# GpSimd left with mask arguments only, ScalarE and VectorE work regrouped around the router's waits, and the tiles' split of the preceding rows moved behind the second gelu and product

## The chip, the cores and the metric

The kernel runs on one core of a Trainium2 chip. TensorE (PE in the rows), ScalarE (ACT), VectorE (DVE) and GpSimd (POOL) each work through a list of instructions of their own, in order, and meet at semaphores; SyncE (SP) issues most of the DMAs. The metric is the time of one execution on the device in microseconds (us), lower is better.

## The reference, cut to what matters

128 x 64 tokens of 128 channels. A bidirectional decay scan over the 64 tokens of each row mixes in a context `v`, and then a routed feed-forward net with 12 experts (two for each token) and a shared one is added. Both stand behind a layer norm.

```python
def _birwkv(r, k, v, w, u):              # k = v = ctx, r = layernorm(x)
    ek = jnp.exp(k)
    Af, Bf = _wkv_scan(ek, v, ew)        # decayed sums of ek*v and of ek, forwards
    Ab, Bb = ...                         # and backwards
    cur = jnp.exp(uc + k)
    wkv = (Af + Ab + cur * v) / (Bf + Bb + cur)
    return sigmoid(r) * wkv
...
x = x + birwkv(layernorm(x), ctx, ctx, w, u)
xf = layernorm(x)                        # 8192 tokens
ys = geglu(xf @ Ws1 + bs1) @ Ws2 + bs2   # shared net
logits = (xf @ Wr + br) / TAU            # 12 experts
top_w, top_idx = softmax(top2(logits))
yE = geglu(xf @ We1[e] + be1[e]) @ We2[e] + be2[e]
x = x + ys + sum over the two experts of top_w * yE
```

## The kernel before

The 8192 tokens are 8 groups `g` of 1024; groups 0 to 3 are the first half, 4 to 7 the second. The engines' lists are written out by hand and nothing reorders them; every operation bears the number of its helper's line.

**Start.** The decay scan is a product with a 64x64 matrix for each channel, `mix` = exp(gaps * w). It is made in NM = 16 steps `i`: an argument `arg` (line 1000 on VectorE for even `i`, line 1469 on GpSimd for odd `i`; the rows call the tile `hid`), a matrix product (line 542), and an exp on ScalarE (line 748). Between arguments VectorE takes the layer norm's statistics (`stats`, line 1025) of groups 0 to 3. `variance` (lines 1033 to 1042), two ScalarE steps `guess` (755, 757) and `scaling` (1049 to 1057) turn them into `lnscale` and `lnbias`. `exps` (764) makes ek = exp(ctx) for a quarter `k` of a half, and `ekv` makes ek*v for it: quarters 0 and 1 on GpSimd (line 1451), 2 and 3 on VectorE (line 1070). `normed1` (1063) and `sigmoids` (769), or `straight` (780), make exp(-layernorm(x)), the sigmoid's part `ex`.

**Channel blocks.** `sums(b)` on TensorE (line 564, 64 small products) makes numerator and denominator for 16 channels; b = 0 to 7 is the first half, 8 to 15 the second. Block `b` needs one of three PSUM pairs and so `quotient(b-3)`. Then, for each block: `den(b)` (1076), `reciprocal(b)` on ScalarE (791, 793), `quotient(b)` (1084, 1087, 1090), `add(b)` (1506 on GpSimd for b < 8, 1095 on VectorE from 8 on).

**Router.** For each group: `normed(g)` (809, 8 instructions) and `high(g)` (822) on ScalarE, `low(g)` (1102) on VectorE, `turnx(g,h)` (576) on TensorE and `outx(g,h)` (833) on ScalarE, twice, `router(g)` (593 to 595), `logits`, `best`, `which` (1108 to 1136), `prefix(g)` (601 to 607), `assign(g)` (1143 to 1158), the exp of `weigh(g)` on ScalarE (841) and its four small VectorE steps (1166 to 1171). Then GpSimd's `dispatch(g)` scatters the group's rows with 16 indirect DMAs (line 1526); `rows` has two buffers, so `high(g)` waits until the scatters of `dispatch(g-2)` have landed. Blocks 8 to 15 run between the router steps of groups 0 to 3. Groups 4 to 7 run with the shared net in between.

**Tiles.** 75 tiles, in 5 rounds of W = 15: 13 of 256 rows and, at c = 7 and 14, two half tiles of 128 rows, so 65 full and 10 half ones. For a tile TensorE does three `tile_up` of six products (lines 696 to 698; k = 0, 1, 2), and between the second and third the `tile_down` (713 to 716) of the tile two before. ScalarE does gelu `k` (953), VectorE the product `k` (1407, `ex<-`). The result's rows are split into two halves in f16: `tile_high` on ScalarE (943) and `tile_low` on VectorE (1396). `outy` (1386) weighs the output of `tile_down` for the tile two before, and GpSimd scatters it (1535). `tile_down(t)` waits for `tile_low(t)` and for `outy(t-1)`; `tile_up(t, k)` waits for the product `k` of tile t-1; `tile_low(t)` waits for `tile_high(t)`.

After the tiles two groups of the shared net are left, and the outputs are read back from DRAM, added and stored.

Of the kernel before, what the change touches and what calls it, by code (L numbers as in the profile page):

```python
# [24 lines left out]
def xattn_ffn_kernel(nc, x, ctx_in, w, u, Ws1, bs1, Ws2, bs2, We1, be1, We2, be2, Wr, br, out):  # L25
# [32 lines left out]
    with ExitStack() as ctx:  # L58
# [157 lines left out]
        ekvp_done = sem("ekvp_done")  # L216
# [214 lines left out]
        with nc.Block() as block:  # L431
            @block.sync
            def _(sp):
# [16 lines left out]
                for k in range(HALF):  # L450

                    if k < 2:
                        sp.wait_ge(ekvp_done, k + 1)
                    else:
                        sp.wait_ge(ekvd_done, k - 1)
                    sp.dma_start(ct[:, k * J:(k + 1) * J, :], cg_d[HALF + k, :, :, :]).then_inc(c_in[k], 16)
# [74 lines left out]
            def _(pe):  # L531
# [14 lines left out]
                def sums(b):  # L546
# [4 lines left out]
                    if b == 0:  # L551
                        pe.wait_ge(ekvp_done, 2)
                        pe.wait_ge(ekvd_done, 2)
                    if b == HB:
                        pe.wait_ge(ekvd_done, 2 + HALF)
# [187 lines left out]
            def _(act):  # L743
# [109 lines left out]
                for i in range(NM):  # L853
                    mixes(i)
                    if i in (7, 9, 11, 13):
                        exps(0, (i - 7) // 2)
                    if i == 12:
                        guess(0)
# [22 lines left out]
                straight(1, 20, 26)  # L881
                weigh(0)
                guess(3)
                normed(1)
                high(1)
                straight(1, 26, 29)
                outx(1, 0)
                straight(1, 29, TH)
                outx(1, 1)
                weigh(1)  # L890
                reciprocal(8)
                reciprocal(9)
                normed(2)
                reciprocal(10)
                high(2)
                outx(2, 0)
                outx(2, 1)
                reciprocal(11)
# [47 lines left out]
                def tile(i, c, expert, first, last):  # L946
                    t, e = W * i + c, expert[c]
                    for k in range(KR):
# [6 lines left out]
                        if k == 0 and not (first and c == 0):  # L955
# [12 lines left out]
            def _(dve):  # L968
# [8 lines left out]
                def mixing():  # L977
# [14 lines left out]
                    for i in range(0, NM, 2):  # L992
                        if i in (6, 8, 10, 12):
                            stats((i - 6) // 2)
                        if i == 12:
                            variance(0, 0, TH)

# [265 lines left out]
                mixing()  # L1263
                scaling(0, 0, TH, 0, -1.0)
                ekv(0, 2)
                normed1(0)
                ekv(0, 3)
# [23 lines left out]
                for k in range(1, HALF):  # L1291
                    stats(k, 1)
                logits(0)
                best(0)
                which(0)
                variance(3, J, TH)
                assign(0)
                weigh(0)
                scaling(3, J, TH, 0, 1.0)
                low(1)  # L1300
                logits(1)
                best(1)
                which(1)
                assign(1)
                weigh(1)
                den(8)
                den(9)
                quotient(8)
                add(8)
                den(10)  # L1310
                quotient(9)
                add(9)
                low(2)
# [5 lines left out]
                den(11)  # L1319
                assign(2)  # L1320
                weigh(2)
                den(12)
                quotient(11)
                add(11)
                quotient(12)
# [247 lines left out]
```

## Time and profile before

| | us |
|---|---|
| median of 3 runs | 561.19 (559.27 to 561.35) |
| the profiled execution, its own time | 561.26 |
| its span | 559.5 |
| busy: PE, DVE, ACT, POOL | 427.0, 419.2, 311.2, 321.9 |
| chain that ended last | PE 53%, DVE 20%, POOL 8%, issue 8%, ACT 7%, DMA 3% |

The profiled execution's own time lies 0.1 us over the median, and 1.8 us over its span, so a microsecond in the rows is one in the metric. No engine is busy for more than 76% of the span, since the kernel is a row of stages with different limits: the start up to 34 us, blocks 0 to 7 up to 73, router and blocks 8 to 15 up to 165, groups 4 to 7 up to 273, tiles from 279 to 519, and the end. The table is to be read by stage.

### The profile page before, as it was taken

Reading aid. Unit: us, or ns where it says so; the run is one execution under the profiler, and the core shown is the slowest. Engines: PE = TensorE matmul, PEld = TensorE weight load, DVE = VectorE, ACT = ScalarE, POOL = GpSimd, SP = SyncE. Lnnn points to the kernel's source line nnn. Section 1 sums busy time; section 2 is a strip of 40 time slices with the busy share of each in tenths; the row PEclk is TensorE's granted clock in tenths of the full one; section 3 lists DMA queues with packets and bytes.
Section 4 is the critical chain, followed back from the end, with each engine's and each line's share of the span. In section 5 each row is a group of like instructions: output and inputs, shape, how many; then the busy total and the mean of one; then the engine's idle time right before and its main releaser. Section 6 shows DMA issues by size and latency. Waiting matters only on the chain.

```text
span 559.5 us, 15409 instructions
## 1 busy us (share of the span) xinstructions
PE 427.0 (76%) x4714; PEld 344.6 (62%) x4714; DVE 419.2 (75%) x1116; ACT 311.2 (56%) x571; POOL 321.9 (58%) x317
## 2 busy tenths in 40 slices
PE   6589407448535677594989999999999999998940
PEld 2278407438413454362778888888888888987630
DVE  6879987387597765676467878778787877877397
ACT  3493665564328658570266666666666666665200
POOL 5802300777776677876427557665665766557370
PEclk9789856658557796896999999999999999999995
DMA  8950031321242545519334454544454433211599
GB/s 218 280 140 2 2 96 39 92 83 58 92 137 85 150 138 171 161 60 144 71 64 96 87 84 92 86 96 80 93 72 79 76 77 85 50 36 38 220 398 284
DMA packets 111549, 61.77 MB, mean 110 GB/s; under 512 B 63475, under 2 KB 104657, under 8 KB 110448
## 3 DMA queue, kind: packets, MB, share of 16 engines
q1 hardware_dynamic: 102896, 43.85, 32.8%
q0 software_dynamic: 8576, 16.93, 10.5%
q8 instruction: 44, 0.72, 0.6%
q14 instruction: 33, 0.27, 0.2%
HBM read 24.53 MB, written 23.63 MB: 86 GB/s over the span
## 4 chain that ended last, share of the span: by engine, by line
PE 53%; DVE 20%; POOL 8%; issue 8%; ACT 7%; DMA 3%; SPq 1%; ACTq 0%; DVEq 0%
POOL sorted_rows L1526 8%; PE p_cy L714 6%; PE p_cy L713 5%; PE p_cy L715 4%; DVE stat L1025 3%; PE p_nd L696 3%; PE p_ga L696 3%; PE p_nd L698 3%; PE p_ga L698 3%; PE p_nd L697 3%; PE p_ga L697 3%; DMA sorted_rows<-rows,slot 2%; PE p_nd L564 2%; PE p_cy L696 2%; PE p_xT L576 2%
## 5 line engine op out<-in xcount | busy, mean ns | idle before, releaser
L1535 POOL DMA_INDIRECT expert_out<-dens,ct x140 | 149.4, 1067 | 99.1 <-issue 68.5
L1526 POOL DMA_INDIRECT sorted_rows<-rows,slot x128 | 131.5, 1027 | 67.2 <-issue 45.1
L953 ACT ACTIVATE xn<-p_nd,vcol 128x256 f32<-128x256 f32 (+1 forms) x150 | 67.7, 452 | 56.6 <-PE p_nd L698 54.5
L1407 DVE SCALAR_TENSOR_TENSOR ex<-p_ga,vup,xn 128x256 f32<-128x256 f32 (+1 forms) x150 | 69.4, 463 | 19.4 <-ACT xn L953 16.1
L714 PE MATMUL p_cy<-region,rows 128*128 x420 | 82.8, 221 | 0.1
L715 PE MATMUL p_cy<-region,rows 128*128 x420 | 82.0, 219 | 0.0
L713 PE MATMUL p_cy<-region,rows 128*128 x420 | 80.6, 220 | 1.7 <-DVE dens L1386 1.7
L1396 DVE SCALAR_TENSOR_TENSOR rows<-ex,rows 128x768 f16<-128x768 f32 (+1 forms) x75 | 68.0, 906 | 17.3 <-ACT rows L943 14.8
L943 ACT ACTIVATE rows<-ex 128x768 f16<-128x768 f32 (+1 forms) x75 | 59.9, 799 | 7.0 <-DVE ex L1407 5.0
L576 PE MATMUL p_xT<-identh,rows 128*128 128x128 f16 x128 | 16.1, 304 | 59.7 <-DVE rows L1102 54.9
L576 PEld LDWEIGHTS p_xT<-identh,rows 128*128 128x128 f16 x128 | 12.6, 139 | 65.9 <-DVE rows L1102 58.1
L953 ACT ACTIVATE xn<-p_cy,vcol 128x256 f32<-128x256 f32 (+1 forms) x75 | 34.5, 460 | 24.6 <-PE p_cy L698 22.6
L714 PEld LDWEIGHTS p_cy<-region,rows 128*128 128x128 f16 x420 | 40.8, 97 | 5.6 <-issue 0.3
L1407 DVE SCALAR_TENSOR_TENSOR ex<-p_rt,vup,xn 128x256 f32<-128x256 f32 (+1 forms) x75 | 34.8, 464 | 12.3 <-ACT xn L953 5.8
L713 PEld LDWEIGHTS p_cy<-region,rows 128*128 128x128 f16 x420 | 40.9, 97 | 4.9 <-issue 2.0
L715 PEld LDWEIGHTS p_cy<-region,rows 128*128 128x128 f16 x420 | 41.2, 98 | 0.0
L1386 DVE TENSOR_TENSOR dens<-p_cy,ct 128x256 f32<-128x256 f32 (+1 forms) x75 | 29.7, 396 | 2.8 <-PE p_cy L716 2.1
L1506 POOL TENSOR_TENSOR acc<-acc,rcp 128x512 f32<-128x512 f32 x8 | 10.7, 1337 | 36.2 <-DVE rcp L1090 36.2
L716 PE MATMUL p_cy<-b2s,ones 128*128 x140 | 31.2, 223 | 0.0
L809 ACT ACTIVATE xn<-acc,lnbias,lnscale 128x128 f32<-128x128 f32 x64 | 25.5, 480 | 8.2 <-DVE lnbias L1057 8.2
L1025 DVE BATCH_NORM_STATS2 stat<-acc 128x6 f32<-128x128 f32 x128 | 25.8, 275 | 1.4 <-POOL acc L1506 1.4
L311 ACT ACTIVATE gl<-p_ga,vcol 128x512 f32<-128x512 f32 x16 | 11.0, 687 | 27.2 <-PE p_ga L334 18.7
(332 smaller groups left out, 1279.5 us busy)
## 6 DMA issues: line engine op xcount, KB each, us to landing
region<-expert_out SPq DMA_DIRECT2D x8, 1024.0 KB, 11.9
acc<-in_x_dram SPq DMA_DIRECT2D x8, 512.0 KB, 6.7
ct<-in_ctx_dram SPq DMA_DIRECT2D x8, 512.0 KB, 7.2
rows<-rows SPq DMA_DIRECT2D x8, 512.0 KB, 3.8
out_dram<-acc SPq DMA_DIRECT2D x8, 512.0 KB, 4.8
wst<-in_L_ffn_We_dram SPq DMA_DIRECT2D x6, 384.0 KB, 4.0
region<-in_L_ffn_We_dram SPq DMA_DIRECT2D x6, 384.0 KB, 3.9
expert_out<-dens,ct POOLq DMA_INDIRECT x140, 2.4
```

Source lines behind the costliest of these rows:

```text
L576: ins = nc.tensor.transpose(p_xT[:, l, j * P:(j + 1) * P], rows[:, k, h * JH + j, 0, l * (C // 2):(l + 1) * (C // 2)].bitcast(F16), identh ...
L696: nc.tensor.matmul(to, wexp[:, 0, cols], xh, start=True, stop=False)
L713: nc.tensor.matmul(to, hh, wh, start=(k == 0), stop=False)
L714: nc.tensor.matmul(to, hh, wl, start=False, stop=False)
L715: nc.tensor.matmul(to, hl, wh, start=False, stop=False)
L943: nc.scalar.activation(thl[:, c % R, 0, :, 0:size(c)], thid[:, c % R, :, 0:size(c)], ACT.Copy, scale=DOWN).then_inc(thi_done, 1)
L953: nc.scalar.activation(tgl[:, k, 0:size(c)], p_tg[k][:, 0:size(c)], ACT.Gelu, scale=DOWN, bias=vcol[:, bass.ds(e * (2 * KR) + KR + k, 1)]) ...
L1025: ins = nc.vector.bn_stats(stat[:, g % HALF * J + j, :], acc[:, g * J + j, :])
L1396: nc.vector.scalar_tensor_tensor(thl[:, c % R, 1, :, 0:size(c)], thid[:, c % R, :, 0:size(c)], DOWN, thl[:, c % R, 0, :, 0:size(c)], ALU.m ...
L1407: nc.vector.scalar_tensor_tensor(thid[:, c % R, k, 0:size(c)], p_ta[k][:, 0:size(c)], vup[:, bass.ds(e * (2 * KR) + k, 1)], tgl[:, k, 0:si ...
L1526: pool.indirect_dma_start(out=sorted_d, out_offset=bass.IndirectOffsetOnAxis(ap=slot[:, k, j, m:m + 1], axis=0), in_=rows[:, k, j, m, :], ...
L1535: pool.indirect_dma_start(out=y_d, out_offset=bass.IndirectOffsetOnAxis(ap=tmeta[:, c, h, 1:2].bitcast(U32), axis=0), in_=tyo[:, c % R, h, ...
```

## The change

Three places are edited. (1) GpSimd's two `ekv` are gone; VectorE does all four quarters, behind `scaling(0)`. `variance(0)` moves from ahead of the argument of i = 12 to behind the last argument, and ScalarE's `guess(0)` from behind step 12 to behind step 14. The context loads of the second half and `sums(0)` wait for VectorE's `ekv` only. (2) Around groups 0 to 3 `guess(3)`, `variance(3)`, `scaling(3)`, the remaining `straight` steps and the `den`, `reciprocal`, `quotient` and `add` of blocks 8 to 15 change their places. (3) In a tile `tile_high` and `tile_low` of the preceding tile follow gelu and product 1 instead of 0.

```diff
-                    if k < 2:
-                        sp.wait_ge(ekvp_done, k + 1)
-                    else:
-                        sp.wait_ge(ekvd_done, k - 1)
+                    sp.wait_ge(ekvd_done, k + 1)
...
-                        pe.wait_ge(ekvp_done, 2)
-                        pe.wait_ge(ekvd_done, 2)
+                        pe.wait_ge(ekvd_done, HALF)
...
                     mixes(i)
+                    if i == 14:
+                        guess(0)
...
-                    if i == 12:
-                        guess(0)
...
                 outx(0, 1)
-                straight(1, 20, 26)
+                guess(3)
+                straight(1, 20, TH)
                 weigh(0)
-                guess(3)
                 normed(1)
                 high(1)
-                straight(1, 26, 29)
+                reciprocal(8)
                 outx(1, 0)
-                straight(1, 29, TH)
                 outx(1, 1)
+                reciprocal(9)
                 weigh(1)
-                reciprocal(8)
-                reciprocal(9)
+                reciprocal(10)
                 normed(2)
...
-                        if k == 0 and not (first and c == 0):
+                        if k == 1 and not (first and c == 0):
                             tile_high(i, c - 1)
...
-                        if i == 12:
-                            variance(0, 0, TH)
...
                 mixing()
+                variance(0, 0, TH)
                 scaling(0, 0, TH, 0, -1.0)
-                ekv(0, 2)
+                for k in range(HALF):
+                    ekv(0, k)
                 normed1(0)
-                ekv(0, 3)
                 normed1(1)
...
+                variance(3, J, TH)
                 logits(0)
                 best(0)
                 which(0)
-                variance(3, J, TH)
+                scaling(3, J, TH, 0, 1.0)
                 assign(0)
                 weigh(0)
-                scaling(3, J, TH, 0, 1.0)
+                den(8)
+                den(9)
                 low(1)
+                quotient(8)
+                add(8)
                 logits(1)
                 best(1)
                 which(1)
+                den(10)
                 assign(1)
                 weigh(1)
-                den(8)
-                den(9)
-                quotient(8)
-                add(8)
-                den(10)
...
-                        if k == 0 and not (first and c == 0):
+                        if k == 1 and not (first and c == 0):
                             tile_low(i, c - 1)
...
-                    if i == 11:
-                        ekv(0)
-                ekv(1)
```

For groups 2 and 3 the regrouping is alike: `den(b)` of a block stands between `which(g)` and `assign(g)`, the `quotient` and `add` of the block before it behind `weigh(g)`.

VectorE's list at the start, before: the six steps of `variance(0)` stand ahead of the last two arguments.

```order
L1000 TENSOR_TENSOR hid<-same,wu 128x512
L1025 BN_STATS stat<-acc 128x6 x8
L1033 TENSOR_TENSOR lns<-stat 128x32
L1034 TENSOR_TENSOR lns<-stat 128x32
L1035 TENSOR_TENSOR lns<-stat 128x32
L1037 SCALAR_TENSOR_TENSOR lns<-lns 128x32
L1040 TENSOR_TENSOR lns<-lns 128x32
L1042 TENSOR_SCALAR lns<-lns 128x32
L1000 TENSOR_TENSOR hid<-same,wu 128x512 x2
L1049 TENSOR_TENSOR lns<-lns 128x32
```

VectorE's list at the same place after it (the arguments are line 990 there, `variance` 1023 to 1032, `scaling` 1039 to 1047, `ekv` 1060).

```order
L1015 BN_STATS stat<-acc 128x6 x8
L990 TENSOR_TENSOR hid<-same,wu 128x512 x2
L1023 TENSOR_TENSOR lns<-stat 128x32
L1024 TENSOR_TENSOR lns<-stat 128x32
...
L1045 TENSOR_TENSOR lnscale<-lns 128x32
L1047 SCALAR_TENSOR_TENSOR lnbias<-lns,lnscale 128x32
L1060 TENSOR_TENSOR region<-region,ct 128x1024 x4
L1053 TENSOR_SCALAR ex<-acc,lnscale,lnbias 128x16x8 x16
```

The arguments now come in one piece, and four `ekv` stand in a row behind the scaling.

ScalarE's list around the router of groups 0 and 1, before (833 is `outx`, 841 `weigh`, 755 and 757 `guess(3)`, 780 `straight`).

```order
L833 ACTIVATE xT<-p_xT 128x1024
L780 ACTIVATE ex<-acc,lnbias,lnscale 128x16x8 x6
L841 ACTIVATE ediff<-diff 128x8
L755 ACTIVATE lns<-lns 128x24
L757 ACTIVATE lns<-lns 128x24
L809 ACTIVATE xn<-acc,lnbias,lnscale 128x128 x8
L822 ACTIVATE rows<-xn 128x8x128
```

The same place after it (828 is `outx`, 836 `weigh`, 750 and 752 `guess(3)`, 775 `straight`).

```order
L828 ACTIVATE xT<-p_xT 128x1024
L750 ACTIVATE lns<-lns 128x24
L752 ACTIVATE lns<-lns 128x24
L775 ACTIVATE ex<-acc,lnbias,lnscale 128x16x8 x12
L836 ACTIVATE ediff<-diff 128x8
L804 ACTIVATE xn<-acc,lnbias,lnscale 128x128 x8
L817 ACTIVATE rows<-xn 128x8x128
```

`guess(3)` has moved ahead of `weigh(0)`, and all twelve remaining `straight` steps between the two.

ScalarE's list in a full tile, before (953 is a gelu, 943 `tile_high`).

```order
L953 ACTIVATE xn<-p_cy,vcol 128x256
L943 ACTIVATE rows<-ex 128x768
L953 ISA
L953 ACTIVATE xn<-p_nd,vcol 128x256
```

The same after it (946 and 936).

```order
L946 ACTIVATE xn<-p_cy,vcol 128x256
L946 ISA
L946 ACTIVATE xn<-p_nd,vcol 128x256
L936 ACTIVATE rows<-ex 128x768
```

The split now stands behind gelu 1, and on VectorE in the same way behind product 1 and ahead of `outy`.

## Rows read from the trace of the kernel before

**Rows 1.** Busy time of each engine by stretch; columns as in the first line.

```profile
core 0: us, PE busy (x) PEld busy (x) DVE busy (x) ACT busy (x) POOL busy (x), PEclk, DMA share, GB/s
...
43.50:73.00 29.50, 18.52 (x321) 17.39 (x315) 28.39 (x70) 17.02 (x33) 8.96 (x7) 0.89 0.02 6
...
185.00:273.00 88.00, 60.13 (x428) 38.26 (x426) 57.51 (x202) 51.04 (x73) 67.20 (x64) 0.81 0.55 138
...
279.30:519.00 239.70, 233.48 (x2743) 203.51 (x2741) 188.00 (x375) 153.16 (x299) 147.44 (x138) 1.00 0.39 76
```

**Rows 2.** The timeline of the start: start, duration, engine, line, tiles [idle before].

```profile
15.93 2.36 POOL L1451 TENSOR_TENSOR region<-region,ct 128x1024 f32<-128x1024 f32 x1 [0.42 <-ACT region L764]
16.20 2.17 DVE L1033 TENSOR_TENSOR lns<-stat 128x32 f32<-128x32 f32 x1
...
20.28 2.35 DVE L1037 SCALAR_TENSOR_TENSOR lns<-lns 128x32 f32<-128x32 f32 x1
...
23.85 2.07 PE L542 MATMUL p_rt<-hid,gaps 128*128 128x512 f32 x2 [5.41 <-DVE hid L1000]
...
26.97 0.19 DVE L1049 TENSOR_TENSOR lns<-lns 128x32 f32<-128x32 f32 x1 [2.48 <-ACT lns L757]
...
32.52 3.79 PE L564 MATMUL p_nd<-region 64*64 64x64 f32 x64 [2.51 <-DVE region L1070]
```

**Rows 3.** The timeline of the router stage, and GpSimd's part of it.

```profile
78.28 4.62 DVE L1070 TENSOR_TENSOR region<-region,ct 128x1024 f32<-128x1024 f32 x4
...
88.30 2.41 ACT L780 ACTIVATE ex<-acc,lnbias,lnscale 128x128 f32<-128x128 f32 x6
...
95.31 0.17 DVE L1171 SCALAR_TENSOR_TENSOR rows<-wfirst,ediff 128x8 f32<-128x8 f32 x1
...
96.40 1.15 POOL L1526 DMA_INDIRECT sorted_rows<-rows,slot  x1 [22.05 <-DVE rows L1171]
...
136.85 1.32 POOL L1526 DMA_INDIRECT sorted_rows<-rows,slot  x1 [0.30 <-issue]
...
141.89 1.04 ACT L822 ACTIVATE rows<-xn 128x1024 f16<-128x1024 f32 x1
...
185.00 0.96 POOL L1526 DMA_INDIRECT sorted_rows<-rows,slot  x1 [5.10 <-issue]
```

**Rows 4.** The chain of work that ended last, one piece: start, duration, what.

```profile
161.03 0.70 DVE acc L1095
```

**Rows 5.** DMA issues by tile: KB each, median us from issue to landing.

```profile
sorted_rows<-rows,slot POOLq DMA_INDIRECT x128, 2.6
```

**Rows 6.** The timeline of the tiles: a start wait, a full tile, a half tile.

```profile
285.26 0.28 PE L696 MATMUL p_nd<-ct,region 128*128 128x256 f16 x1 [0.48 <-DVE ex L1407]
...
294.22 0.41 DVE L1386 TENSOR_TENSOR dens<-p_cy,ct 128x256 f32<-128x256 f32 x1
...
294.91 0.27 PE L698 MATMUL p_nd<-ct,region 128*128 128x256 f16 x1
...
295.21 0.84 ACT L943 ACTIVATE rows<-ex 128x768 f16<-128x768 f32 x1
...
295.35 0.22 PE L713 MATMUL p_cy<-region,rows 128*128 x1
...
295.96 0.46 ACT L953 ACTIVATE xn<-p_nd,vcol 128x256 f32<-128x256 f32 x1
...
296.08 0.96 DVE L1396 SCALAR_TENSOR_TENSOR rows<-ex,rows 128x768 f16<-128x768 f32 x1 [0.25 <-ACT rows L943]
...
298.49 0.22 PE L713 MATMUL p_cy<-region,rows 128*128 x1
...
300.09 0.48 DVE L1407 SCALAR_TENSOR_TENSOR ex<-p_ga,vup,xn 128x256 f32<-128x256 f32 x1
...
300.34 0.22 PE L696 MATMUL p_cy<-hid,region 128*128 128x128 f16 x1
...
301.39 0.23 PE L713 MATMUL p_cy<-region,rows 128*128 x1
```

More of the change, by code:

```diff
@@ L215, in xattn_ffn_kernel @@
         ek_done = sem("ek_done")
-        ekvp_done = sem("ekvp_done")
         ekvd_done = sem("ekvd_done")
@@ L551, in sums @@
                     if b == 0:
-                        pe.wait_ge(ekvp_done, 2)
-                        pe.wait_ge(ekvd_done, 2)
+                        pe.wait_ge(ekvd_done, HALF)
                     if b == HB:
-                        pe.wait_ge(ekvd_done, 2 + HALF)
+                        pe.wait_ge(ekvd_done, 2 * HALF)
                     if b >= 3:
@@ L880, in _ @@
                 outx(0, 1)
-                straight(1, 20, 26)
+                guess(3)
+                straight(1, 20, TH)
                 weigh(0)
-                guess(3)
                 normed(1)
                 high(1)
-                straight(1, 26, 29)
+                reciprocal(8)
                 outx(1, 0)
-                straight(1, 29, TH)
                 outx(1, 1)
+                reciprocal(9)
                 weigh(1)
-                reciprocal(8)
-                reciprocal(9)
+                reciprocal(10)
                 normed(2)
-                reciprocal(10)
                 high(2)
+                reciprocal(11)
                 outx(2, 0)
                 outx(2, 1)
-                reciprocal(11)
                 weigh(2)
@@ L1303, in _ @@
                 which(1)
+                den(10)
                 assign(1)
                 weigh(1)
-                den(8)
-                den(9)
-                quotient(8)
-                add(8)
-                den(10)
                 quotient(9)
                 add(9)
+                den(11)
                 low(2)
@@ L1318, in _ @@
                 which(2)
-                den(11)
+                den(12)
                 assign(2)
                 weigh(2)
-                den(12)
                 quotient(11)
                 add(11)
+                den(13)
                 quotient(12)
                 add(12)
-                den(13)
                 low(3)
@@ L1330, in _ @@
                 add(13)
+                den(14)
                 logits(3)
@@ L1333, in _ @@
                 which(3)
-                den(14)
+                den(15)
                 assign(3)
                 weigh(3)
-                den(15)
                 quotient(14)
@@ L1446, in behind @@
                     const(ins())
-                def ekv(k):
-                    pool.wait_ge(ek_done, k + 1)
-                    pool.wait_ge(c_in[k], 16)
-                    nc.gpsimd.tensor_tensor(ek[:, 0, k * J:(k + 1) * J, :], ek[:, 1, k * J:(k + 1) * J, :],
-                                            ct[:, k * J:(k + 1) * J, :], ALU.mult).then_inc(ekvp_done, 1)
                 nc.gpsimd.iota(apart[:, :], pattern=[[1, T_LEN]], base=0, channel_multiplier=-1,
```

## The prediction

> **What bounds the kernel now.** I read the profile by stage, first the busy times of the stretches, then the timeline where an engine that should set the pace stands idle, then the one piece of the chain of waits that joins two stages. Blocks 0 to 7 are VectorE's: from 43.5 to 73 us it is busy for 28.4 of 29.5 us [rows 1], so whatever comes earlier at the start of that stretch comes earlier at its end. From 96.4 us on GpSimd scatters without a break except one of 5.1 us at 185.0 [rows 3]; from 185 to 273 its busy 67.2 us and the 0.3 us between any two of its 64 scatters (19 us) fill the 88 us [rows 1]. In the tiles TensorE is busy for 233.5 of 239.7 us [rows 1], and a full tile takes it 3.14 us (295.35 to 298.49) [rows 6]. So there are three questions: what the start gives, what gives way ahead of the scatter at 185, and whether TensorE in the tiles is fed better or worse.
>
> **Start.** TensorE waits 5.41 us for the argument of i = 12, which stands on VectorE behind `variance(0)` [rows 2]. Those six steps on 32 columns are slow only here: the first takes 2.17 us and the fourth 2.35, and both end with one of GpSimd's 2.36 us `ekv`, while `scaling`'s step of the same size takes 0.19 at 26.97 [rows 2]. So the two engines got in each other's way, and the path held both.
> The Trainium skill, page "SBUF — State Buffer", section "SBUF: two separate sides", says that VectorE (with two SBUF inputs) and GpSimd share a pair of ports under an exclusive lock that is held for a whole instruction. The rows agree, 2.17 against 0.19. By that rule the one GpSimd argument left beside the new `variance(0)` can still hold one of its steps, for at most the argument's length, and my sum would stay, since the next paragraph has 1.5 us to spare there.
> Afterwards: arguments 12 and 14 come straight behind the statistics. The steps of the mask then run through at the pace that they had before 17 us, and step 15's exp ends near 23.5. With `variance(0)` over near 21.0 and `guess(0)` in ScalarE's list behind step 14 (22.5), `scaling(0)` starts at 23.0 instead of 26.97, a gain of 4.0. Its five steps of 0.2 take 1.05, so the `ekv` start at 24.05. Four of them in a row take VectorE 4.62 [rows 3]: they end at 28.7. `sums(0)` waits for the last, and started at 32.52 with the last `ekv` [rows 2]: 3.8 us earlier. That is what VectorE's two additional `ekv` leave of the 4.0 and of what stood between. The other inputs of `den(0)` to `den(2)` keep up: `normed1` (2 x 2.1 us) ends at 33, the sigmoids at 34, while `den(2)` waits for TensorE in any case. Cover: if the mask were late, `sums(b)` would wait for steps 2b+1 only, so nothing is lost there. SyncE's context loads now wait for `ekv` at 25 to 28.7; they are wanted above 60 us, and nothing behind them in its queue before 70. Term 1: **-3.8**, bounded by 0 (a mask held by DMA or GpSimd as before) and -5.4 (the whole idle time).
>
> **Router.** `variance(3)`, six steps on 24 columns of 0.16 us, ahead of `logits(0)` fills a wait of 0.6 for TensorE and costs 0.3; `scaling(3)` stands in the wait for `prefix(0)`. On ScalarE `weigh(0)` now stands behind twelve `straight` steps. Six take 2.41 [rows 3], twelve 4.8; they begin when `guess(3)` is over, at 90.1 on the old scale, and end at 94.9, where VectorE wanted `weigh(0)` half a us before its last step, which ran at 95.31 [rows 3]; I put it and so the first scatter (96.40) 0.4 later. `normed(1)` gains 1.4, `low(2)` could gain 5: blocks 8 to 15 no longer stand ahead of it. But `high(2)` and `high(3)` must wait for landed scatters. The last of `dispatch(1)` starts at 136.85 [rows 3] and lands 2.6 us later [rows 5], at 139.45; `high(3)` starts at 141.89 [rows 3]. With the 0.4 it can start at 139.85: a gain of 2.0, and no more, however well the rest goes. Behind it the list is as long as before, less one `den` of 0.6 that goes ahead of `logits(3)`. `add(15)` [rows 4] and everything up to the scatter at 185.0 therefore move by 2.0 + 0.6. The 32 scatters in between keep their pace and move by 3.8 - 0.4 only, so the break of 5.1 shrinks to 2.1 and doesn't close, and the whole gain reaches `dispatch(4)`. From there on both GpSimd's list and the chain through `high(g)` hang on that one start. Term 2: **-2.6**, bounded by +0.4 (no gain behind a late first scatter) and -4.0 (1.4 of `low(1)`, taken through all four groups).
>
> **Tiles.** In a full tile gate bank 1 is ready at 295.2 (294.91 + 0.27), but ScalarE does `tile_high` first (295.21, 0.84) and gelu 1 at 295.96 [rows 6]. With gelu 1 at 295.35, `tile_high` comes at 295.73, `tile_low` at 296.6 instead of 296.08, and `outy` ends at 297.9 where it ended at 297.77. Product 1 comes a full microsecond earlier, at 295.9. TensorE wants `tile_low` and `outy` at 298.49 [rows 6]: they are there 0.9 and 0.6 us ahead. So TensorE is not held in a full tile, and gains nothing where it never waits. It waits at two places. At 285.26 it waits 0.48 us for product 1 of the second tile [rows 6], behind the first `tile_low`. And at a half tile, the products of the preceding tile come too late: product 1 ends at 300.57, while twelve half-width matrix products stretch from 300.34 to 301.39 [rows 6], 1.05 us. A full-width product takes 0.11, from the four between 294.91 and 295.35, so twelve of half the width would need 0.66. There are 10 half tiles: 3.9 us at most. I take 2.5 of it and the 0.5. Term 3: **-3.0**, bounded by -7 (if TensorE's issue gets ahead everywhere by the earlier product 1, 0.05 us in each of 65 tiles more) and +6 (below). GpSimd's scatters (2 x 1.3 us a tile) keep up either way.
>
> **Sum.** 561.3 (the profiled execution's own time) - 3.8 - 2.6 - 3.0 = 551.9; against the median of 561.2 it is the same within 0.1. I forecast 552.
>
> **Rivals.**
> (A) The tiles give nothing: TensorE's loss at half tiles is its own issue of short products, not the wait. For it: the gap stays after the product is there. Then 561.3 - 6.4 = 554.9.
> (B) Slower: `outy`, the last thing that `tile_down` waits for, comes too close. Today in a full tile it ends at 294.63, 0.72 us ahead of the `tile_down` at 295.35 [rows 6]; I get 0.6. If TensorE needs more head start than that, every full tile pays. The nearest price is the 0.17 us by which it hesitates ahead of 301.39 in the half tile's neighbourhood; over 65 tiles that is 11 us, and with the start and router gains 561.3 - 6.4 + 11 = 565.9. It decides below a head start of about 0.5 us. Against it: product 1, which holds the issue today as closely as `outy` does, goes a microsecond earlier.
> (C) The router gives nothing: the first scatter is late by more, or `high(3)` waits on something that the list doesn't show. 561.3 - 3.8 - 3.0 = 554.5.
> (D) The start gives nothing, because the mask is held by GpSimd's arguments: with 1.0 us each in the rows, and two left, the step could cost 2. 561.3 - 1.8 - 5.6 = 553.9.
> (E) The change doesn't do what it says: `variance(0)` beside GpSimd's last argument is as slow as before and ends near 24. Then `scaling` is at 24.5, and 1.5 of term 1 goes: 553.4.
>
> **Chances and range.** My forecast (within 2 us) 0.45, A 0.15, C 0.10, D and E together 0.10, better than 549 (term 3 near its lower bound) 0.10, B with part or all of its price 0.10. A difference under 0.5% (2.8 us) is about what a measurement of this kernel can't tell from no change. Faster by more needs under 558.4: 0.86 in these cases, less A and B together in part, so 0.84; within 0.5% 0.10, slower 0.06. The range that leaves out 2 in 10 goes from 547.5 to 558.
>
> **What would show it.** Start: `variance(0)`'s steps at 0.2 us each but for one, no idle time over 1 us before TensorE's step 12, `sums(0)` near 28.7. Router: first scatter near 93.0, `high(3)` right behind the landing of `dispatch(1)`, `dispatch(4)` near 178.6 behind a break of about 2 us, the last scatter near 265.7. Tiles: full tiles at 3.14 us, the 239.7 us stretch near 236.7; the gap ahead of 285.26 gone. The forecast is wrong if `sums(0)` starts after 30, if the break at `dispatch(4)` stays at 5, or if a full tile takes over 3.2 us.

## The result, and the profile after

The changed kernel takes 554.52 us (median of 4 runs, 553.3 to 556.98) against 560.87 for the kernel before. The ratio is 0.9895, with an interval of 0.9851 to 0.9939: 6.35 us less, where 9.3 were forecast. The time is inside the forecast's range (547.5 to 558), but 2.5 us above the forecast itself. Most of the missing gain, 2.1 us, goes back to one step. A second set of runs gave 554.64, ratio 0.9873 (0.9842 to 0.9904). The profiled execution took 555.21 and its span is 553.1.

The start, in the timeline of the changed kernel (start, duration, engine, line, tiles, idle before):

```profile
18.64 0.21 DVE L1023 TENSOR_TENSOR lns<-stat 128x32 f32<-128x32 f32 x1
...
18.93 1.08 POOL L1454 TENSOR_TENSOR hid<-same,wu 128x512 f32<-128x512 f32 x1 [0.79 <-PE p_xT L538]
19.02 1.04 DVE L1027 SCALAR_TENSOR_TENSOR lns<-lns 128x32 f32<-128x32 f32 x1
...
21.06 1.10 PE L538 MATMUL p_rt<-hid,gaps 128*128 128x512 f32 x2 [0.29 <-ACT region L743]
...
23.24 0.19 DVE L1039 TENSOR_TENSOR lns<-lns 128x32 f32<-128x32 f32 x1 [2.62 <-ACT lns L752]
...
24.29 4.62 DVE L1060 TENSOR_TENSOR region<-region,ct 128x1024 f32<-128x1024 f32 x4
...
29.06 3.79 PE L559 MATMUL p_nd<-region 64*64 64x64 f32 x64 [6.05 <-DVE region L1060]
```

These answer to [rows 2]. The steps of `variance(0)` take 0.21 us, and one of them 1.04, until GpSimd's last argument ends. TensorE's idle 5.41 us inside the mask is gone; what it waits for now is the fourth `ekv`, 6.05 us at `sums(0)`, which starts at 29.06 instead of 32.52.

The router, GpSimd and VectorE around `low(1)`, around `high(2)` and `low(2)`, and around the start of `high(3)` and of `dispatch(4)` (1508 is the scatter, 1092 `low`, 1074 and 1077 two steps of `quotient`, 817 `high`):

```profile
93.12 1.15 POOL L1508 DMA_INDIRECT sorted_rows<-rows,slot  x1 [22.23 <-DVE rows L1161]
94.57 0.96 POOL L1508 DMA_INDIRECT sorted_rows<-rows,slot  x1 [0.30 <-issue]
95.68 1.23 DVE L1092 TENSOR_TENSOR rows<-xn,rows 128x1024 f16<-128x1024 f32 x1 [1.07 <-ACT rows L817]
95.84 1.90 POOL L1508 DMA_INDIRECT sorted_rows<-rows,slot  x1 [0.30 <-issue]
96.86 0.69 DVE L1074 TENSOR_TENSOR dens<-dens,rcp 128x512 f32<-128x512 f32 x1
...
116.40 1.06 ACT L817 ACTIVATE rows<-xn 128x1024 f16<-128x1024 f32 x1 [5.39 <-DMA sorted_rows<-rows,slot]
117.49 1.23 DVE L1092 TENSOR_TENSOR rows<-xn,rows 128x1024 f16<-128x1024 f32 x1 [5.81 <-ACT rows L817]
117.80 1.75 POOL L1508 DMA_INDIRECT sorted_rows<-rows,slot  x1 [0.30 <-issue]
...
135.83 1.23 POOL L1508 DMA_INDIRECT sorted_rows<-rows,slot  x1 [0.30 <-issue]
...
138.48 1.06 ACT L817 ACTIVATE rows<-xn 128x1024 f16<-128x1024 f32 x1 [3.66 <-DMA sorted_rows<-rows,slot]
...
181.68 0.96 POOL L1508 DMA_INDIRECT sorted_rows<-rows,slot  x1 [2.06 <-issue]
```

`high(3)` does what the forecast said: it now waits for a landing (3.66 us, releaser DMA) and starts 2.65 us after the last scatter of `dispatch(1)` starts. The break ahead of `dispatch(4)` is 2.06 us instead of 5.10 [rows 3]. But the last scatter of `dispatch(1)` starts at 135.83, only 1.0 earlier than in [rows 3] although the first is 3.3 earlier: some scatters take 1.90 and 1.75 us, where a plain one takes 0.96. GpSimd's 32 scatters of `dispatch(0)` and `(1)`, as one row, of the kernel before:

```profile
L1526 POOL DMA_INDIRECT sorted_rows<-rows,slot x32 | 32.3, 1010 | 31.5 <-DVE rows L1171 22.1 <-issue 9.5
```

and of the changed one (busy us, mean ns of one):

```profile
L1508 POOL DMA_INDIRECT sorted_rows<-rows,slot x32 | 34.5, 1078 | 31.7 <-DVE rows L1161 22.2 <-issue 9.4
```

The same work takes 2.2 us more. So `dispatch(4)` came at 181.68 and not at 178.6.

The tiles. From the first product of the fourth tile to that of the last `tile_down` but one, in windows, of the kernel before:

```profile
287.81:514.88 227.07, 224.15 (x2649) 196.27 (x2646) 181.25 (x362) 148.04 (x289) 144.48 (x135) 1.00 0.40 78
```

and of the changed one:

```profile
283.00:507.74 224.74, 221.97 (x2648) 197.22 (x2646) 184.81 (x363) 149.58 (x289) 153.20 (x135) 1.00 0.42 78
```

2.3 us less, with TensorE as full as before. Where, one group of each side shows: the `tile_down` products of line 713, over the same stretch, before,

```profile
L714 PE MATMUL p_cy<-region,rows 128*128 x405 | 79.6, 221 | 0.1
...
L713 PE MATMUL p_cy<-region,rows 128*128 x406 | 77.7, 220 | 1.0 <-DVE dens L1386 0.9
```

and after (708 and 709):

```profile
L709 PE MATMUL p_cy<-region,rows 128*128 x405 | 78.8, 221 | 0.1
...
L708 PE MATMUL p_cy<-region,rows 128*128 x405 | 76.8, 220 | 0.0
```

The little that TensorE lost at `tile_down` is gone (1.0 us of idle time put down to `outy`, and 1.7 of these groups' busy time). A half tile of the changed kernel looks like this:

```profile
342.20 0.22 PE L691 MATMUL p_cy<-hid,region 128*128 128x128 f16 x1
342.25 0.22 PE L692 MATMUL p_cy<-hid,region 128*128 128x128 f16 x1
...
342.56 0.23 PE L691 MATMUL p_nd<-hid,region 128*128 128x128 f16 x1
342.62 0.22 PE L692 MATMUL p_nd<-hid,region 128*128 128x128 f16 x1
...
342.93 0.23 PE L693 MATMUL p_ga<-hid,region 128*128 128x128 f16 x1
...
343.17 0.23 PE L708 MATMUL p_cy<-region,rows 128*128 x1
```

Its twelve half-width products still take 0.97 us (342.20 to 343.17), against 1.05 in [rows 6], although product 1 of the preceding tile is now there 0.9 us ahead. Over the ten half tiles the mean is 1.04 us before and 1.03 after, so that loss stayed.

### The profile page after: what moved, and what is told of

It reads as the page before. It is cut to its first block, busy times and chain, and to the rows that moved or that the text cites. A ratio compares the mean times of both kernels' runs of the same rounds, so it can differ in the third digit from the quotient of the medians.

```text
span 553.1 us, 15407 instructions
## 1 busy us (share of the span) xinstructions
PE 424.9 (77%) x4714; PEld 347.3 (63%) x4714; DVE 421.2 (76%) x1118; ACT 313.0 (57%) x571; POOL 328.4 (59%) x315
## 4 chain that ended last, share of the span: by engine, by line
PE 48%; DVE 4%; issue 2%; ACT 0%; DVEq 0%; ACTq 0%
PE p_cy L709 5%; PE p_cy L708 5%; PE p_cy L710 4%; PE p_nd L691 3%; PE p_ga L691 3%; PE p_ga L693 3%; PE p_nd L693 3%; PE p_nd L692 3%; PE p_ga L692 3%; PE p_cy L691 2%; DVE acc L386 2%; PE p_cy L711 2%; PE p_cy L692 1%; PE p_cy L693 1%; PE p_rt L693 1%
## 5 line engine op out<-in xcount | busy, mean ns | idle before, releaser
L1517 POOL DMA_INDIRECT expert_out<-dens,ct x140 | 158.4, 1131 | 88.4 <-DVE dens L1377 50.8
L1508 POOL DMA_INDIRECT sorted_rows<-rows,slot x128 | 133.3, 1041 | 63.4 <-issue 41.2
L946 ACT ACTIVATE xn<-p_nd,vcol 128x256 f32<-128x256 f32 (+1 forms) x150 | 68.9, 459 | 58.6 <-PE p_nd L693 56.3
L559 PE MATMUL p_nd<-region 64*64 64x64 f32 x384 | 22.6, 286 | 6.4 <-DVE region L1060 6.0
```

The costliest lines, as they stand in the source:

```text
L946: nc.scalar.activation(tgl[:, k, 0:size(c)], p_tg[k][:, 0:size(c)], ACT.Gelu, scale=DOWN, bias=vcol[:, bass.ds(e * (2 * KR) + KR + k, 1)]) ...
L1508: pool.indirect_dma_start(out=sorted_d, out_offset=bass.IndirectOffsetOnAxis(ap=slot[:, k, j, m:m + 1], axis=0), in_=rows[:, k, j, m, :], ...
L1517: pool.indirect_dma_start(out=y_d, out_offset=bass.IndirectOffsetOnAxis(ap=tmeta[:, c, h, 1:2].bitcast(U32), axis=0), in_=tyo[:, c % R, h, ...
```

## The experiments

Times are against the kernel before, run beside each on the same chip; an interval follows each ratio.

**Each part alone.** Three kernels: the kernel before with part 1, with part 2, with part 3 of the diff.

```diff
+                variance(0, 0, TH)
                 scaling(0, 0, TH, 0, -1.0)
-                ekv(0, 2)
+                for k in range(HALF):
+                    ekv(0, k)
```

> The kernel before with part 1 alone (GpSimd without ekv, variance(0) behind the last argument, guess(0) behind step 14). Theory: the start's gain of 3.5 us at sums(0) (29.06 against 32.52 in the changed kernel) goes through whole, since VectorE's work behind it, the router and the scatters all hang on it: sums(0) near 29.0, first scatter near 92.9, dispatch(4) near 181.5 behind a break of still about 5 us, last scatter of the router near 268.6, time 561 - 3.5 = 557.4. Rival: a part of it is lost at the scatters, as in the changed kernel, where 32 of them took 44.2 us for 42.1; then dispatch(4) is near 183.5 and the time 559.4.

556.87 us, ratio 0.9917 (0.989 to 0.9943): 4.1 us by the medians. `sums(0)` starts at 29.74, the first scatter at 93.42, the last at 268.10 (forecast here: 268.6). The gain goes through. The 32 scatters take their old pace, 41.72 us from the first to the last.

```diff
+                guess(3)
+                straight(1, 20, TH)
                 weigh(0)
-                guess(3)
...
                 low(1)
+                quotient(8)
+                add(8)
```

> The kernel before with part 2 alone (the regrouping around groups 0 to 3). Theory: it moves high(3) by nothing that lasts, since the 32 scatters of dispatch(0) and (1) slow down from 42.1 to 44.2 us by VectorE's quotient right behind low(g): first scatter near 96.6, dispatch(4) within 0.7 us of 185.0 behind a break of about 2 us, and 2 us gained only behind it, between 185 and 273: 561 - 2 = 559. Rival, the forecast's own step: the scatters keep their pace, dispatch(4) near 182.4, time 558.3. Rival C: nothing, 561.

560.51 us, ratio 0.9986 (0.9964 to 1.0008): half a microsecond, which can't be told from none. `dispatch(4)` starts at 185.04 behind a break of 1.88 us; the 32 scatters take 43.64 us. The forecast's step doesn't hold. Of the theory the landmarks up to `dispatch(4)` came, but not the 2 us that it expected behind it (559), and its cause, `quotient`, is tried below.

```diff
-                        if k == 0 and not (first and c == 0):
+                        if k == 1 and not (first and c == 0):
                             tile_low(i, c - 1)
```

> The kernel before with part 3 alone (tile_high and tile_low behind k = 1). Theory: TensorE's loss at the half tiles is its own and stays, so that the tile stretch gets shorter by 1 to 2 us only, spread over the full tiles: 561 - 1.5 = 559.5. Rival, the forecast's own step: half tiles give 2.5 us and the stage's start 0.5, time 558. Rival A: nothing, 561. Rival B: slower, 572.

558.74 us, ratio 0.9954 (0.9931 to 0.9977): 2.3 us by the medians. The stretch from the fourth tile to the last but one takes 224.66 us; in the three traces with the old order it takes 227.07, 226.29 and 226.50. So 1.9 us come there, and at the stage's start, from the first tile to the fourth, 0.3 (8.07 and 8.10 against 7.78, where it runs through; stalls of 1 to 2 us come there in traces of either order, as in the kernel before's own, 9.81). The size is near the forecast's 3.0, the place is not. The half tiles' twelve products lose what they lost before. Between the two orders, in the traces of all the kernels (three old, eleven new), the `tile_down` of the 63 full tiles in the stretch goes from 1.25 us to 1.22 on average, 1.6 us in all. It is uneven: 0.04 to 0.08 us at six of the thirteen full positions of a round, 0.02 or nothing at the others. Half tiles' `tile_down` get slower by 0.4 in all, and the products of `tile_up` faster by 0.6.

**The scatters, first theory.** Is it `quotient` right behind `low(g)` that slows them?

```diff
                 low(1)
-                quotient(8)
-                add(8)
                 logits(1)
                 best(1)
                 which(1)
+                quotient(8)
+                add(8)
```

> The changed kernel with quotient and add of blocks 8, 10 and 13 moved from right behind low(g) to behind which(g), g = 1 to 3 (and den(14) with the last). Theory: the scatters that took 1.90, 1.75 and 1.74 us took so long because VectorE had low(g) and two steps of quotient in a row without a break; with them apart each of these takes at most 1.25, the 32 scatters of dispatch(0) and (1) 43.0 us instead of 44.2, high(3) starts 1 us earlier, and dispatch(4) 0.8 to 1.5 us earlier than in the changed kernel (181.68): 553.5. Rival: the slow scatters follow from something else (the queue, the landed bytes) and stay: 554.5, or the blocks come late by the later quotient(8), and dispatch(4) with them: 556.

555.79 us, ratio 0.9903 (0.9876 to 0.993). The theory falls: `quotient` is away, and the third scatters take 1.91 and 1.74 us as before. In VectorE's and GpSimd's timeline of this kernel:

```profile
96.14 1.23 DVE L1092 TENSOR_TENSOR rows<-xn,rows 128x1024 f16<-128x1024 f32 x1 [1.06 <-ACT rows L817]
96.30 1.91 POOL L1508 DMA_INDIRECT sorted_rows<-rows,slot  x1 [0.30 <-issue]
```

The scatter ends at 98.20, 0.83 us after `low(1)`'s end at 97.37. In the changed kernel it is the same 0.83 (96.91 and 97.74, 118.72 and 119.54). So for the third scatters it is `low(g)` alone. The other scatters did get faster (42.30 us for the 32), and `high(3)` started at 137.30 instead of 138.48. But `dispatch(4)` came at 182.70, 0.5 us later than in the changed kernel when both are taken from `sums(0)` (29.55 and 29.06). The moved `quotient` and `add` are late in VectorE's list, which may be why; that was not tried.

**The scatters, second theory.** A scatter is held by the one VectorE instruction that is under way. This was tried by cutting that instruction, with the changed kernel run again beside it.

> The changed kernel once more, for a narrower interval and a second profile. The three parts alone gave 4.1, 0.5 and 2.3 us (0.9917, 0.9986 and 0.9954 of the kernel before), 7.6 us as a product; the changed kernel's first runs gave 5.9. If the parts add up it lies near 553.4; if part 2 eats what the others give, near 555.

554.64 us, ratio 0.9873 (0.9842 to 0.9904). The 32 scatters take 43.92 us, `dispatch(4)` starts behind a break of 2.31. The parts' differences (4.1, 0.5 and 2.3 by the medians) add up to 6.9 us, and the changed kernel gains 6.15 to 6.35: they add up as far as the runs can tell. (The product named in the expectation is 8.0 us by the ratios, not 7.6.)

```diff
-                    nc.vector.tensor_tensor(rows[:, k, :, 0, C // 2:C].bitcast(F16), xn[:, :, :],
-                                            rows[:, k, :, 0, 0:C // 2].bitcast(F16), ALU.subtract).then_inc(lo_done, 1)
+                    for j in range(0, J, J // 2):
+                        js = slice(j, j + J // 2)
+                        ins = nc.vector.tensor_tensor(rows[:, k, js, 0, C // 2:C].bitcast(F16), xn[:, js, :],
+                                                      rows[:, k, js, 0, 0:C // 2].bitcast(F16), ALU.subtract)
+                    ins.then_inc(lo_done, 1)
```

> The changed kernel with each low(g) in two instructions of 128x512 instead of one of 128x1024. Theory: a scatter needs VectorE's leave once, 0.13 us after its start, and waits there until the VectorE instruction under way ends; it then takes 0.83 us more. So the third scatter of dispatch(0) and (1), which starts 0.15 and 0.31 us after low(g) and took 1.90 and 1.75, waits for the first half only: 1.30 and 1.15. The 32 scatters: 42.8 instead of 43.94; high(3) 1.1 earlier than 138.48, dispatch(4) 0.5 to 1.1 earlier than 181.68, time 0.5 to 1.5 under the changed kernel's. Rival: the slow scatters come from the length of VectorE's busy stretch (low(g) and quotient in a row): they keep 1.9 and 1.75.

549.93 us (549.28 to 550.67), ratio 0.9803 (0.9777 to 0.983): 4.7 us less than the changed kernel beside it, for one instruction cut in two. The rows around `low(1)`, and the later landmarks:

```profile
95.09 1.29 DVE L1094 TENSOR_TENSOR rows<-xn,rows 128x512 f16<-128x512 f32 x2 [1.05 <-ACT rows L817]
95.24 1.37 POOL L1511 DMA_INDIRECT sorted_rows<-rows,slot  x1 [0.30 <-issue]
...
135.13 1.06 ACT L817 ACTIVATE rows<-xn 128x1024 f16<-128x1024 f32 x1 [2.12 <-DMA sorted_rows<-rows,slot]
...
177.75 0.95 POOL L1511 DMA_INDIRECT sorted_rows<-rows,slot  x1 [2.63 <-issue]
```

The third scatters take 1.37 and 1.21 instead of 1.90 and 1.75, and the 32 of them 41.19 us. That is even less than the expected 42.8, since the other scatters meet VectorE at other moments too. `high(3)` still waits for the landing and starts 3.3 us earlier, `dispatch(4)` 3.9 us earlier; 0.6 of both is this trace's earlier `sums(0)` (28.44).

```diff
+                        for a in range(0, KW, KW // 3):
+                            z = a + KW // 3
+                            ins = nc.vector.scalar_tensor_tensor(wexp[:, 1, e * KW + a:e * KW + z], stage[e % 4][:, a:z], UP,
```

> As the one before, and VectorE's instruction of weights(e) (128x1152, 1.35 us) in three of 128x384. Theory: in dispatch(4) to (7), where GpSimd scatters without a break, the scatters that take 1.3 to 2.1 us wait for these instructions; in all they lose 4.75 us over 0.957 each (2.50, 1.32, 0.08, 0.85). With thirds 2 to 3 us of this go, and the end with them: 551.5 to 552.5, faster than the changed kernel by 2 to 3. Rival: the time from dispatch(4) to the last scatter is held by the chain through high(g) and TensorE, and nothing comes of it: 554.5.

549.87 us, ratio 0.979 (0.9761 to 0.9819), the same as with `low` alone. The longest scatter of `dispatch(4)` to `(7)` takes 1.35 us instead of 2.13, but there are more that are held a little: over 0.957 us each they lose 3.1 us in all, against 4.2 with `low` alone and 4.75 in the changed kernel. From `dispatch(4)` to the last scatter it is 84.3 us against 85.2. The expected 2 to 3 us did not come; at most 1 can be read, and the times don't show it.

**Is it a scatter's start that counts?** Two kernels with uneven pieces, one run of each.

```diff
+                    for js in (slice(0, 6), slice(6, J)):
```

> The changed kernel with low(g) in two instructions of 6 and 2 of the 8 columns of tokens, 128x768 and 128x256. Theory (a scatter is let in only between two VectorE instructions, asked for 0.13 us after its start, and takes 0.83 from there): the third scatter of dispatch(0) starts 0.15 us after low and waits for the end of the first piece, 0.95 us long by the 0.68 of a half and the 1.23 of the whole: 1.62 us; that of dispatch(1), 0.31 after low: 1.47. Rival, it goes by VectorE's whole busy stretch: 1.90 and 1.75 as in one piece.

```profile
95.64 1.29 DVE L1093 TENSOR_TENSOR rows<-xn,rows 128x768 f16<-128x768 f32 x2 [1.10 <-ACT rows L817]
95.78 1.65 POOL L1510 DMA_INDIRECT sorted_rows<-rows,slot  x1 [0.30 <-issue]
```

550.70 us. The third scatters take 1.65 and 1.48 us, where 1.62 and 1.47 were expected. The rival's 1.90 and 1.75 did not come.

```diff
+                    for js in (slice(0, 2), slice(2, J)):
```

> The same the other way round, 128x256 and then 128x768. Theory: the third scatter of dispatch(0) asks 0.28 us after the start of low, in the first piece (0.41 us long), and gets in behind it: 1.08 us; that of dispatch(1) asks 0.44 us after it, when the second piece is under way, and waits for its end: 1.75 to 1.8 us. Rival, it goes by VectorE's busy share: both like the halves, 1.37 and 1.21.

```profile
96.56 1.29 DVE L1093 TENSOR_TENSOR rows<-xn,rows 128x256 f16<-128x256 f32 x2 [1.34 <-ACT rows L817]
96.70 1.13 POOL L1510 DMA_INDIRECT sorted_rows<-rows,slot  x1 [0.30 <-issue]
...
117.18 1.30 DVE L1093 TENSOR_TENSOR rows<-xn,rows 128x256 f16<-128x256 f32 x2 [4.55 <-ACT rows L817]
117.50 0.95 POOL L1510 DMA_INDIRECT sorted_rows<-rows,slot  x1 [0.30 <-issue]
```

551.05 us. The third scatters take 1.13 us for 1.08, but 0.95 where 1.75 was expected; the rival's 1.37 and 1.21 did not come either. The second piece starts at 117.52 (the row merges the two), after the scatter's start and before the moment 0.13 us into it at which the theory let it ask. So the question is settled at the start: a VectorE instruction that begins later does not hold it, even if it is under way 0.13 us on. Put that way, the rule was laid over the 1778 scatters of this kind (all but the first of each trace) in the 14 traces at hand. Held is a scatter if a VectorE instruction with two SBUF inputs started at least 0.05 us ahead of it and is still under way 0.13 us behind its start; it then ends 0.83 us after that instruction, and otherwise takes 0.957 us. 1769 of them come within 0.06 us, among them 159 of the 164 that took or should have taken over 1.2. The 0.05 was fitted on these same traces, and it is loose: in the five long ones that it misses, the VectorE instruction had started only 0.034 to 0.046 us ahead and held the scatter all the same.

**What is part 2 worth, and the split without it?** Parts 1 and 3 without part 2, and the same with `low(g)` in halves.

```diff
-                guess(3)
-                straight(1, 20, TH)
+                straight(1, 20, 26)
                 weigh(0)
+                guess(3)
```

> The kernel before with parts 1 and 3, without the regrouping (part 2). Theory: part 2 as it stands is worth nothing, since the 32 scatters of dispatch(0) and (1) take 41.7 us without it and 43.9 with it: dispatch(4) near 183 with a break of over 5 us, time 554.5, the same as the changed kernel. Rival: part 2 gives its 2.6, and this kernel lies at 557.

553.82 us, ratio 0.9895 (0.9857 to 0.9933): the changed kernel's time without the whole regrouping. `dispatch(4)` starts 153.3 us after `sums(0)`, behind a break of 5.73:

```profile
139.00 1.04 ACT L817 ACTIVATE rows<-xn 128x1024 f16<-128x1024 f32 x1
...
182.50 0.96 POOL L1510 DMA_INDIRECT sorted_rows<-rows,slot  x1 [5.73 <-issue]
```

`high(3)` waits for nothing there: without part 2 it is ScalarE's own list that is late, as the forecast had it for the kernel before.

```diff
+                    for j in range(0, J, J // 2):
```

> The same with low(g) in two instructions. Theory: here the scatters lose little to low(g) (0.5 and 1.2 us in all in dispatch(0) and (1)), so the split gives 0.5 to 1.5 us: 553 to 554, and part 2 with the split (549.93) against this one is worth what the forecast gave it, 2.6, and more. Rival: the split helps both alike by 4 to 5 us through something else (normed and outx earlier, say): 550, and part 2 stays worth nothing.

553.44 us, ratio 0.9885 (0.9858 to 0.9912). So the four kernels stand like this (us):

| | `low` in one | `low` in two |
|---|---|---|
| parts 1 and 3 | 553.82 | 553.44 |
| all parts | 554.64 | 549.93 |

The rows come from two sets of runs on two chips; the kernel before is 560.49 in the upper and 560.79 in the lower. As far as the intervals tell (about 2 us either way), neither the regrouping nor the cut is worth anything alone, and together they give 4. Without the regrouping the break of 5 to 6 us ahead of `dispatch(4)` takes up whatever the scatters lose or win.

**Head start in the tiles.** `outy` ahead of `tile_low`:

```diff
+                        if k == 1 and not (first and c < 2):
+                            outy(i, c - 2, first)
                         if k == 1 and not (first and c == 0):
                             tile_low(i, c - 1)
-                        if k == 1 and not (first and c < 2):
-                            outy(i, c - 2, first)
```

> The changed kernel with outy ahead of tile_low on VectorE. Theory: TensorE's tile_down is free of a loss wherever both are there 0.58 us ahead; outy then leads by 1.55 us instead of 0.61, tile_low by 0.5 instead of 0.94, and nothing changes but within 1 us: 554 to 555.5. Rival B's mechanism at its edge: 0.5 us is too close, each of 65 tile_down loses 0.1 us as it did before the change at 0.7 for outy, and the stage takes 227 to 231 us from the fourth tile to the last but one instead of 224.74: 557 to 561.

555.33 us, ratio 0.9905 (0.9875 to 0.9934), and the stretch takes 224.58 us, against 224.74 and 224.82 in the two traces of the changed kernel. At one `tile_down` next to a half tile `tile_low` ends only 0.14 us ahead of it:

```profile
343.33 0.95 DVE L1387 SCALAR_TENSOR_TENSOR rows<-ex,rows 128x768 f16<-128x768 f32 x1
...
344.42 0.23 PE L708 MATMUL p_cy<-region,rows 128*128 x1
```

It takes 1.50 us, just as in the changed kernel, where both operands are there 0.25 us ahead or more. So 0.14 us is enough, and how close `outy` and `tile_low` come sets nothing here.

## Why the prediction was right, and where it was wrong

**Start (-3.8): right.** Every landmark came within 0.4 us: arguments in one piece, one step of `variance(0)` held by GpSimd's argument, `scaling(0)` at 23.24 for 23.0, `ekv` at 24.29 for 24.05, `sums(0)` at 29.06 for 28.7. Over all traces `sums(0)` starts at 33.0 in the old order (three traces, 32.52 to 33.63) and at 29.4 in the new (eleven, 28.44 to 30.10), 3.6 us. Rivals D and E fall.

**Router (-2.6): here the forecast failed.** The step is "the 32 scatters in between keep their pace". Two of the steps around it were right: `high(3)` is bound by the landing of `dispatch(1)`, and the first scatter is late by about 0.25 us against the start (forecast 0.4). But the 32 scatters took 43.9 instead of 41.8 us, and since `high(3)` hangs on the landing, its gain of 2.0 us was given back whole: measured from `sums(0)`, it starts at 109.4 us in the first profiles of both kernels. What was left is about the 0.6 of the one `den`.

That the break ahead of `dispatch(4)` shrank to 2.06 us, as forecast (2.1), is a coincidence and no sign of the mechanism. The forecast had it shrink because `dispatch(4)` comes earlier; it shrank because the 64 scatters ahead of it took 86.5 us instead of 83.5. With part 2 alone it shrank to 1.88 while `dispatch(4)` stood at 185.04, where it was before.

Measured from `sums(0)`, `dispatch(4)` starts at 153.1 us (mean of four traces without part 2, 152.5 to 153.4) and 152.6 with it (four, 152.1 to 152.9): 0.5 us. With `low` cut, so that the scatters do keep their pace, it is at 149.9 (four, 149.3 to 150.2), 3.3 us: the whole term is there and 0.7 more, as the 32 scatters then take 41.3 us, less than the 41.8 of before. In time, part 2 alone gave 0.5 us, as rival C had it, but not for C's reasons: the first scatter was hardly late, and `high(3)` waited for what it was said to wait for.

The cut is worth more than these 2.7 us between 152.6 and 149.9. Measured from `sums(0)`, the last scatter of the router starts at 238.7 us with part 2 and `low` whole and at 234.7 with `low` cut (four traces each), 4.0 us. So 1.2 of it come behind `dispatch(4)`, where `low(4)` to `low(7)` are cut too; no run cut the first groups' alone, and that stretch differs by more than this from trace to trace (last section).

Why the pace changed can be read from the rows. Before, `low(2)` came at a moment that ScalarE's list set: `high(2)` waited for nothing, and neither did `high(3)` [rows 3].

```profile
120.48 1.04 ACT L822 ACTIVATE rows<-xn 128x1024 f16<-128x1024 f32 x1
```

With part 2, `high(g+2)` is released by the landing of GpSimd's own scatters (116.40 and 138.48 in the changed kernel), and `low(g+2)` follows it at a fixed distance. So it meets `dispatch(g+1)` at the same place each time, 0.31 us ahead of the third scatter, in `dispatch(1)` and again in `(2)`. In `dispatch(0)` `low(1)` meets the third scatter as well, 0.16 us ahead, and there it is chance, since `high(1)` waits for no landing. That is about the worst place for an instruction of 1.23 us in a series of scatters 1.26 us apart. That the lock-in follows from the release is read from the traces with part 2 and one `low`; no run shifted the phase alone. It is also not the whole 2.2 us: in the first 32 scatters `low` costs 1.7 us in the changed kernel against 0.45 before, and the other 0.9 is lost to the steps of `quotient`, `add` and the router that now fall on scatters.

The forecast had this interference in its hands, in the paragraph on the start, for GpSimd's arithmetic, and did not carry it over to GpSimd's scatters. The Trainium skill, page "SBUF — State Buffer", section "SBUF: two separate sides", names a trap of this kind: a DMA issued from GpSimd has its descriptors written by GpSimd, which is locked out of the shared ports while VectorE runs an operation in a 2-port mode, such as an f32 copy in SBUF. `low` is an operation of another kind, a subtraction of two SBUF inputs, and here the measurement decides: it held the scatter too, 1.90 us against 0.96.

**Tiles (-3.0): the size nearly right, the place wrong, so the size is luck in part.** Measured 1.9 to 2.3 us in the traces and 2.3 in time. The 2.5 us named for the half tiles were not there: their products lose the same with product 1 ready 0.9 us ahead as with 0.2, so they do not wait for it; the rows show nothing else that they wait for, which is rival A's reason. The gain came instead where the forecast had only its lower bound, in full tiles (0.03 us each on average; the bound took 0.05). The stage's start gave 0.3 for 0.5. The full tiles away from the half ones take 3.13 us on average (28 of them), where they took 3.17 in the kernel before's trace; 3.14 was forecast, unchanged.

That full tiles could not gain, because "TensorE is not held" in them, was the mis-read. The bound's reason, that TensorE's issue gets ahead by the earlier product 1, is left by elimination. The profile puts the idle time at `tile_down` down to `outy`, but both operands of `tile_down` come closer in the changed kernel than before, by the median of 70 tiles 0.96 us ahead instead of 1.40 for `tile_low` and 0.66 instead of 0.73 for `outy`, and yet the loss is smaller. No run moved product 1 alone, so this cause is argued and not shown. Rival B fell: with `outy` first, `tile_low` ends 0.14 to 0.23 us ahead of `tile_down` at eight places, 0.48 by the median, at no cost in the stretch.

**Sum.** 3.6 + 0.5 + 2.2 = 6.3, against 6.35 and 6.15 measured. The forecast's terms add up to 9.4, so 3.1 us of gain are missing: 2.1 of them are the router term, 0.8 the tiles and 0.2 the start. The time itself missed by 2.5 only, since the kernel before came out at 560.87 where the forecast started from 561.3.

**A better version.** The changed kernel with `low(g)` in two instructions takes 549.93 us, 0.9803 of the kernel before (0.9777 to 0.983).

## What to carry to other kernels

Before a wait is moved from one engine's own list to a transfer's landing, ask at which phase the work behind it will now meet the engine that issues the transfers; a loop closed this way repeats the same collision in every round. Where GpSimd issues DMAs back to back, no VectorE instruction with two SBUF inputs should be long beside them: cut in two it costs VectorE 0.06 us and can give the whole chain its pace back. And a change that closes a break makes the resource behind the break matter, so edits that are worth nothing alone should be tried together.

## What the runs showed of the hardware

- A GpSimd scatter (128 rows, 0.957 us) that starts while VectorE has an instruction with two SBUF inputs under way, one that lasts more than 0.13 us into the scatter, is held to that instruction's end and ends 0.83 us after it. The longest took 2.14 us. VectorE instructions one of whose inputs is in PSUM did not hold it (132 scatters began beside one that had 0.4 us or more to go, and each took its usual time), and between two instructions in a row it gets in. Whether it is the scatter's reading of its row numbers (`slot`, in SBUF) that waits or something later in it, no run separates.
- On VectorE's side the pieces run one behind the other as if nothing had happened: 1.29 us for two halves against 1.23 for the whole, with the same scatter beside them.
- The twelve half-width products (128x128) of a half tile run at 0.055 us each until about the fifth and then partly at 0.08 to 0.17, with 0.23 from the last one to `tile_down`, whether product 1 is there 0.2 or 0.9 us ahead. It is not the width alone: the twenty products of a `tile_down`, also 128 columns wide, take 1.12 us in some tiles of the changed kernel, 0.056 each throughout. What makes the difference stays open.
- The granted clock in the tile stretch was full (1.00 in the windows above) in both orders, so the 2.3 us there are not a matter of the clock.
- One trace is not enough for a stretch: from `dispatch(4)` to the last scatter, with the same instructions and `low` and `weights` whole, it took 87.05, 84.97, 85.89, 85.75, 84.18, 85.00 and 87.35 us in seven traces. The 2.05 us that the two first profiles seem to show there are of that kind.
